# An attention and FFN layer on eight cores: w_down is transposed in its own buffer, and the first FFN's weights are loaded in another order

### Which function is being tuned?

```python
qkv = x @ W_qkv.T + b_qkv                    # W_qkv [3072, 1024] f32
attn = softmax(einsum('bhnlm', q * 0.125, k))  # 16 heads of 64, blocks of 64 tokens
x = layernorm(x + (attn @ v) @ W_out.T + b_out)
gate = x @ (w_gate / 127).T                  # w_gate, w_up [3072, 1024] int32
up   = x @ (w_up / 127).T
h    = silu(gate) * up
x = layernorm(x + h @ (w_down / 127).T)      # w_down [1024, 3072] int32
```

### Which lines change?

Only gate and up weights now go through the staging in `wgu`. The FFN's loads of gate and up wait for their own stores (`gu_stores`), and the first pair's first two sets are issued right after the preparation. w_down is transposed straight into the slots of `wdb` where the first FFN reads it, and stored to `wdT_s` from there, for the later pairs. The first four chunks are transposed behind the preparation, the other twenty within the first FFN's down projection, each when its slot has been read by TensorE and stored. The first pair no longer loads w_down through ScalarE's queue. Pairs 1 to 7 load as before.

```diff
             pjobs = []
-            for nat, dstT, nch in ((wg_nat, wgT_s, KCH), (wu_nat, wuT_s, KCH), (wd_nat, wdT_s, MCH)):
-                for k in range(nch):
-                    pjobs.append((nat, dstT, k, HID if nch == KCH else E))
+            for nat, dstT in ((wg_nat, wgT_s), (wu_nat, wuT_s)):
+                for k in range(KCH):
+                    pjobs.append((nat, dstT, k))
...
+            def wdb_slot(k):
+                base = ((k // 2) % 2) * 2 * E + (k % 2) * E
+                return wdb[:, base:base + E]
+
+            def emit_wdt(k, extra=()):
+                par = str(k % 2)
+                w = [("sgd" + str(k // 6), 16)] + list(extra)
+                if k >= 2:
+                    w.append(("spt" + par + "!", mil["wdt", k - 2]))
+                if k >= 4:
+                    w.append(("sps" + par, mil["wdst", k - 4]))
+                P.do("sync", lambda q, k=k: q.dma_start(
+                    out=wdb_slot(k), in_=wd_nat[:, k * 128:(k + 1) * 128], transpose=True),
+                    inc="spt" + par, amt=16, waits=w)
+                mil["wdt", k] = P.c["spt" + par]
+
+            def emit_wdst(k):
+                par = str(k % 2)
+                w = [("spt" + par, mil["wdt", k])]
+                if k >= 2:
+                    w.append(("sps" + par + "!", mil["wdst", k - 2]))
+                P.do("gpsimd", lambda q, k=k: q.dma_start(
+                    out=wdT_s[k * 128:(k + 1) * 128, 0:E], in_=wdb_slot(k)),
+                    inc="sps" + par, amt=16, waits=w)
+                mil["wdst", k] = P.c["sps" + par]
...
-                mil["prep_stores0"] = P.c["sps0"]
-                mil["prep_stores1"] = P.c["sps1"]
+                mil["gu_stores0"] = P.c["sps0"]
+                mil["gu_stores1"] = P.c["sps1"]
+                emit_wgu_set(0, 0)
+                emit_wgu_set(0, 1)
+                for k in range(4):
+                    emit_wdt(k)
+                for k in range(4):
+                    emit_wdst(k)
...
-                if p == 1:
+                if p == 1 and s > 0:
                     for g in (0, 1):
                         emit_wgu_set(s, g)
                     for m in (0, 1):
...
-                     ("sps0", mil.get("prep_stores0", 0)), ("sps1", mil.get("prep_stores1", 0)),
+                     ("sps0", mil.get("gu_stores0", 0)), ("sps1", mil.get("gu_stores1", 0)),
...
-                    w = [mil["wd_dma", s, m // 2], ("ve", mil["hmul", s, m])]
+                    w = [(("spt" + str(m % 2), mil["wdt", m]) if s == 0
+                          else mil["wd_dma", s, m // 2]), ("ve", mil["hmul", s, m])]
...
                     if m % 2 == 1 and (m + 3) // 2 < MCH // 2:
-                        emit_wd(s, (m + 3) // 2)
+                        j2 = (m + 3) // 2
+                        if s == 0:
+                            for k in (2 * j2, 2 * j2 + 1):
+                                emit_wdt(k, extra=[("pe", mil["down_m", 0, 2 * j2 - 3])])
+                                emit_wdst(k)
+                        else:
+                            emit_wd(s, j2)
                 mil["down_done", s] = P.c["pe"]
+                if s == 0:
+                    mil["prep_stores0"] = P.c["sps0"]
+                    mil["prep_stores1"] = P.c["sps1"]
```

More of the change, by code:

```diff
@@ L250, in body @@
             pjobs = []
-            for nat, dstT, nch in ((wg_nat, wgT_s, KCH), (wu_nat, wuT_s, KCH), (wd_nat, wdT_s, MCH)):
-                for k in range(nch):
-                    pjobs.append((nat, dstT, k, HID if nch == KCH else E))
+            for nat, dstT in ((wg_nat, wgT_s), (wu_nat, wuT_s)):
+                for k in range(KCH):
+                    pjobs.append((nat, dstT, k))
             def job_chunkidx(j):
[L256 to L261, removed]
+                nat, dstT, k = pjobs[j]
+                return (0 if dstT is wgT_s else 4) + k // 2
             def emit_ptrans(j):
-                nat, dstT, k, wid = pjobs[j]
+                nat, dstT, k = pjobs[j]
                 par = j % 2
[L266 to L272, removed]
+                stg = wgu[:, par * 4096: par * 4096 + HID]
+                castsem = ("sgg" if dstT is wgT_s else "sgu") + str(k // 2)
                 P.do("sync", lambda q, nat=nat, k=k, stg=stg: q.dma_start(
@@ L279, in emit_pstore @@
             def emit_pstore(j):
-                nat, dstT, k, wid = pjobs[j]
+                nat, dstT, k = pjobs[j]
                 par = j % 2
-                stg = wgu[:, par * 4096: par * 4096 + wid]
-                P.do("gpsimd", lambda q, dstT=dstT, k=k, stg=stg, wid=wid: q.dma_start(
-                    out=dstT[k * 128:(k + 1) * 128, 0:wid], in_=stg),
+                stg = wgu[:, par * 4096: par * 4096 + HID]
+                P.do("gpsimd", lambda q, dstT=dstT, k=k, stg=stg: q.dma_start(
+                    out=dstT[k * 128:(k + 1) * 128, 0:HID], in_=stg),
                     inc="sps" + str(par), amt=16,
@@ L753, in ffn @@
                     P.do("gpsimd", lambda q: q.dma_start(out=dbg_t["d_wdb"], in_=wdb[:]),
-                         inc="sb8", amt=16, waits=[("sd0", 16), ("sd1", 16)])
+                         inc="sb8", amt=16,
+                         waits=([("spt0", mil["wdt", 2]), ("spt1", mil["wdt", 3])]
+                                if s == 0 else [("sd0", 16), ("sd1", 16)]))
                     mil["dump_wdb"] = 16
```

### Where does the old version spend its time?

How to read it: one execution, slowest core, us unless ns; L and a number is a source line. 1 busy time by engine, 2 the same in 40 slices (tenths; PEclk the granted TensorE clock), 3 DMA queues, 4 the chain that set the end, 5 groups by cost and what they waited for, 6 DMA issues and landing times.

```text
span 3038.6 us, 26700 instructions; the slowest of 8 cores (2999.9 to 3038.6 us)
## 1 busy us (share of the span) xinstructions
PE 1982.3 (65%) x10368; PEld 990.2 (33%) x10368; DVE 741.9 (24%) x1218; ACT 467.8 (15%) x867; POOL 81.3 (3%) x116
## 2 busy tenths in 40 slices
PE   0065000497678867796769766977689666976696
PEld 0033000243344334343434333434333343433342
DVE  0022000311432133313331243123320333123311
ACT  0011000111112121202211111111210221112110
POOL 2000001000000000000000000000000000000000
PEclk9986555698679977797779866997789776986698
DMA  9999997344004411251115310431134111520042
GB/s 126 122 174 146 147 139 146 101 146 124 14 21 118 132 35 35 77 159 49 35 35 160 90 21 28 125 117 29 35 97 146 42 35 38 163 83 1 14 125 97
DMA packets 328411, 268.19 MB, mean 88 GB/s; under 512 B 113712, under 2 KB 287808, under 8 KB 328288
## 3 DMA queue, kind: packets, MB, share of 16 engines
q1 hardware_dynamic: 241408, 127.94, 19.0%
q0 software_dynamic: 60768, 88.21, 16.4%
q10 hardware_dynamic: 26112, 50.34, 5.1%
HBM read 239.19 MB, written 62.91 MB: 99 GB/s over the span
## 4 chain that ended last, share of the span: by engine, by line
PE 55%; DMA 17%; DVE 16%; SPq 5%; issue 3%; ACT 3%; DVEq 0%; ACTq 0%; POOL 0%; POOLq 0%
PE ps L718 22%; PE ps L345 7%; PE ps L770 7%; PE ps L530 6%; DMA wdb<-wdT_s 5%; SPq L225 4%; PE ps L379 3%; DMA wgu<-wu_nat 3%; DMA wgu<-wd_nat 3%; DMA wgu<-wg_nat 2%; DVE attnT L494 2%; DVE diag L464 2%; PE ps L428 2%; PE ps L422 2%; DVE stats L447 2%
## 5 line engine op out<-in xcount | busy, mean ns | idle before, releaser
L718 PE MATMUL ps<-x1T,wgu 128*128 128x512 bf16 x3072 | 678.1, 384 | 14.1 <-DVE x1T L650 12.2
L718 PEld LDWEIGHTS ps<-x1T,wgu 128*128 128x128 bf16 x3072 | 302.9, 99 | 387.5 <-issue 36.5
L770 PE MATMUL ps<-wdb,hT 128*128 128x512 bf16 x1536 | 343.4, 381 | 42.3 <-DMA wdb<-wdT_s 34.2
L345 PE MATMUL ps<-xT,RWqkv 128*128 128x256 bf16 x2048 | 259.2, 294 | 166.2 <-DMA RWqkv<-qkv_nat 144.0
L345 PEld LDWEIGHTS ps<-xT,RWqkv 128*128 128x128 bf16 x2048 | 201.0, 105 | 224.2 <-issue 170.0
L736 DVE TENSOR_TENSOR hT<-silu,ps 128x512 bf16<-128x512 bf16 x192 | 132.0, 688 | 555.5 <-PE ps L718 515.8
L485 PE MATMUL ps<-diag,expb 128*128 128x128 bf16 x512 | 65.5, 308 | 307.8 <-DVE diag L464 307.8
L770 PEld LDWEIGHTS ps<-wdb,hT 128*128 128x128 bf16 x1536 | 146.3, 98 | 239.4 <-issue 75.9
L530 PE MATMUL ps<-RWout,aoT 128*128 128x512 bf16 x512 | 192.9, 544 | 30.3 <-DVE aoT L519 30.3
L730 ACT ACTIVATE silu<-ps 128x512 bf16<-128x512 f32 x192 | 114.7, 597 | 519.4 <-PE ps L718 519.3
L353 ACT ACTIVATE qkT<-ps,bqkvT_s 128x256 bf16<-128x256 f32 x256 | 121.4, 474 | 405.0 <-PE ps L345 405.0
(11 more groups left out here) (68 smaller groups left out, 1060.9 us busy)
## 6 DMA issues: line engine op xcount, KB each, us to landing
wdb<-wdT_s ACTq DMA_DIRECT2D x96, 512.0 KB, 3.6
wgu<-wgT_s SPq DMA_DIRECT2D x64, 768.0 KB, 5.3
wgu<-wuT_s SPq DMA_DIRECT2D x64, 768.0 KB, 7.6
xf<-x POOLq DMA_DIRECT2D x16, 1024.0 KB, 6.2
y<-x POOLq DMA_DIRECT2D x16, 1024.0 KB, 6.7
xb<-x POOLq DMA_DIRECT2D x16, 512.0 KB, 9.1
qkv_nat<-wqkv POOLq DMA_DIRECT2D x4, 1536.0 KB, 50.3
wg_nat<-wg POOLq DMA_DIRECT2D x4, 1536.0 KB, 64.0
```

The source lines that it names most:

```text
L345: P.do("tensor", lambda tn, c=c, k=k, bank=bank: tn.matmul(ps01[:, bank * 512:bank * 512 + 256], RWqkv[:, k * 3 * E + c * 128: k * 3 * E + ...
L718: P.do("tensor", lambda tn, wi=wi, k=k, mi_=mi_, boff=boff, pair=pair: tn.matmul(pair[:, wi * 512:(wi + 1) * 512], wgu[:, boff + wi * (KCH ...
L770: P.do("tensor", lambda tn, m=m, l=l, half=half, wslot=wslot, coff=coff: tn.matmul(psl[l][:, half * 512:(half + 1) * 512], hT[:, m * 512 + ...
```

### What were the times without the change?

| what | us |
|---|---|
| time before, median of 2 runs | 3135.78 (3126.84 to 3144.72) |
| profiled execution's own time | 3040.12 |
| its span, slowest core (core 5) | 3038.6 |
| span of the eight cores | 2999.9 to 3038.6 |
| PE busy (matmuls) | 1982.3 (65%) |
| DVE busy | 741.9 (24%) |
| ACT busy | 467.8 (15%) |
| PE busy from 300 to 540 us | 0.00 |
| PE busy from 620 to 660 us | 40.00 |

### What happened to the run time?

Run time went down by 3.3%.

The changed kernel takes 2937.3 us (median of 13 runs) where the kernel before takes 3038.73 us (median of 10). The ratio is 0.9666, with a 95% interval of 0.963 to 0.9701: 3.3% or 101 us faster.

The account below looks back on a forecast made before the run. Weight preparation was taken to bound the first 730 us, with w_down loads on ScalarE's queue blocking tile 1's attention. 159 us gained, less 15 for gate and up and 20 for down, gave 124 us: 3012 us, range 2975 to 3050.

Parts of the forecast that it names:

- The base: Whole kernel: time before the change, 3136 us, the median of two runs, from which 124 us were taken off.
- The wait that bounds the stage: First 730 us: w_down loads on ScalarE's queue wait for every prepared store, holding tile 1's exponential 268.8 us.
- The start of the FFN: First FFN: needs only gate and up stores, 414.7 us, and first set; starts near 437 instead of 596.15, 159 gained.
- one term of contention: First weight set: 5.0 us undisturbed, estimated at 20 us beside three w_down casts, from transposes slowed under casts.
- 15 us more for gate and up: First FFN's gate and up, 85.87 us before: 15 us added by late weight sets and a clock low after idling.
- 20 us more for the first down projection: First down projection, 46.6 us before: twenty transposes at about 3.3 us, hardly overlapping, make 66, some 20 us more.

### Why was the prediction right in kind and wrong in size?

The main cause of the 101 us is that the first FFN's gate and up weights no longer wait until w_down has been transposed and stored. With these new waits kept and only tile 1's attention held back, the kernel still took 0.9679 of the time before (0.96 to 0.9758), where the whole change takes 0.9666. Freeing ScalarE's queue alone, with w_down still in front, brought only 1.2% (0.9878, 0.9799 to 0.9956). In the traces the first gate matmul starts at 451.6 us instead of 580.9 (medians over the cores), 129 us earlier; gate and up then take 10.6 us longer and down 17.6 us longer, and 129.3 - 10.6 - 17.6 = 101 us stay.

The forecast was 3012 us, with a range of 2975 to 3050; the kernel took 2937.3 us. The mechanism was right, but two terms of the sum were mis-sized, and their errors partly cancel. The base from which the gain was taken off was 97 us too high, and this alone puts the measured time below the range. The gain at the start of the first FFN was put 24 us too large. Term by term:

- **The base: failed.** 124 us were taken off 3136 us, the median of two runs, although the profiled execution, given beside them, had taken 3040 us. The time before is 3038.73 us. With it as the base the same sum would have given 2915 us, 22 us below the measured time instead of 75 us above. The forecast ratio, 0.9605, does not contain this error, and lies 0.6% from the measured 0.9666.
- **The wait that bounds the stage: held.** The forecast said that loads of w_down, issued on ScalarE's queue ahead of tile 1's exponentials, hold up the attention, and that everything waits for w_down's stores at 539 us. Both were there: with that queue freed alone, the attention ran early and TensorE waited 216.8 us for weights.
- **The start of the FFN, forecast at 437 us instead of 596, 159 us earlier: failed.** The stores of w_up ended at 415.3 us, as forecast (414.7), but the first weight set, put at 20 us, took 45: TensorE started at 460.9 us on the slowest core. That is 135 us earlier than in the kernel before on its slowest core, so the term was 24 us too large. The cause is the DMA work of w_down's last three casts (transfers on GpSimd's queue that turn int32 in DRAM into bf16), which the change issues at 411 us, just ahead of the weight loads. With these casts left out, the FFN started near 414 us and the kernel took 0.9502 (0.9462 to 0.9542) of the time before. With the same casts issued behind the first loads, it started near 410 us, but then waited for its later sets, gate and up took 131 us, and nothing was gained beyond the change (0.9654, 0.9601 to 0.9707). The forecast saw the casts and gave them one term of contention, from a transpose beside one cast at a time (18.1 us against 10.8); here three casts ran at once beside the loads.
- **15 us more for gate and up, from late sets and a low clock: near.** Measured 10.8 us on the slowest core (96.7 against 85.87): 9.4 us of it is the wait for the third set. Only 1.5 us is left for the clock and all else. The granted clock was 0.50 (1.2 GHz) from 400 us to the first matmul, and 0.63 on average from 492.6 to 500 us, behind that wait; but the kernel before began the same stage at 0.50 too, from 596.1 to 601 us, so its 85.87 us already held such a start.
- **20 us more for the first down projection: near, by luck.** Measured 17.6 us. The forecast named earlier stores and matmuls as what the transposes wait for, but priced only the transposes: twenty that hardly overlap, at 3.3 us each (the row it cites has 3.6). With the twenty stores left out and the transposes kept, down took 48.2 us against 46.6 before: the transposes by themselves nearly keep up, and the stores of each chunk beside them are the cost.

The Trainium skill, "DMA: Bandwidth & Descriptors", section "Issuing engines are not separate DMA queues", states that DMAs issued from the scalar, sync or gpsimd engine all run on the same 16 DMA engines and interleave. The runs agree: with GpSimd's casts ahead of it SyncE's first weight set took some 45 us, with the casts moved behind it some 10 us, and there they delayed the next sets.

### What carries over to other kernels?

Work taken off the chain ahead of a stage is not gone: ask which of its DMA transfers still run while the stage loads its inputs, and count the bytes owed up to the end of the stage, not only the first load. An earlier start of a stage fed by DMA gains little if the same transfers only move in among its later loads: here a start 42 us earlier let the next stage begin 4 us earlier. Where a buffer is filled, read and also stored, price the loop with the store in it: in the first down projection here the stores made it 64.2 us instead of 48.2. And take the base of a forecast from an execution of the kind that will be compared: the base was the largest error here.

### What did the runs show of the hardware?

The issue of a load on SyncE's queue can itself take long when GpSimd's casts are under way. In the changed kernel, with three casts issued at 410.9 us, issuing the second set of gate and up weights (two loads) took 18.94 and 18.04 us. In a run that issued the casts behind these loads, at 437.4 us, the same two issues took 2.18 and 3.90 us. The eight cores agree: 14.5 to 20.1 us for such an issue in the first kernel, 1.3 to 3.9 us in the second. SyncE's queue in the changed kernel, from 415 us on:

```profile
415.37 0.40 SPq L692 DMA_DIRECT2D wgu<-wgT_s  x1
415.82 1.05 SPq L692 DMA_DIRECT2D wgu<-wuT_s  x1
416.93 18.94 SPq L692 DMA_DIRECT2D wgu<-wgT_s  x1
435.91 18.04 SPq L692 DMA_DIRECT2D wgu<-wuT_s  x1
454.06 22.10 SPq L291 DMA_TRANSPOSE wdb<-wd_nat  x4
476.26 0.53 SPq L692 DMA_DIRECT2D wgu<-wgT_s  x1
```

The same queue with the three casts issued at 437.4 us, from the second set on; the casts are then under way when a later load is issued, which takes 16.05 us:

```profile
411.90 2.18 SPq L694 DMA_DIRECT2D wgu<-wgT_s  x1
414.12 3.90 SPq L694 DMA_DIRECT2D wgu<-wuT_s  x1
418.13 13.20 SPq L291 DMA_TRANSPOSE wdb<-wd_nat  x4
434.59 0.37 SPq L694 DMA_DIRECT2D wgu<-wgT_s  x1
...
466.69 16.05 SPq L694 DMA_DIRECT2D wgu<-wuT_s  x1
```

So the four transposes behind the second set are issued from 454 us in one case and from 418 in the other. The third set's load stands behind them in the queue, at 476.26 us in the changed kernel. That cost little there: TensorE ended its first 48 matmuls, which free the third set's half of the buffer, only near 472.6 us, so the queue held this load by some 4 us. What holds the issue was not shown.
